# A layer norm's mean taken out by matrices on TensorE, its variance by ScalarE, in a routed mixture-of-experts kernel

### What does this kernel compute?

```python
# x: (8, 256, 128)
hidden = gelu(x @ down_W.T + down_b)                    # 32 wide
hidden = expert_of_domain(hidden) + domain_emb[idx]
z = hidden @ up_W.T + up_b + x
mu, var = z.mean(-1), ((z - mu) ** 2).mean(-1)
x = (z - mu) * rsqrt(var + 1e-5) * ln_gamma + ln_beta   # first norm
h = (x - x.mean(-1)) * rsqrt(x.var(-1) + 1e-5) * ln_g + ln_b
h = (h - h.mean(1)) * rsqrt(h.var(1) + 1e-8) * gamma(subject) + beta(subject)
gates, idx = top_k(softmax(h @ router_w), 2); gates /= gates.sum(-1)
y = sum_over_2(gates * (relu(h @ exp_w1[e] + exp_b1[e]) @ exp_w2[e] + exp_b2[e]))
return x + y
```

### What was edited?

The up-projection's weights get their row means subtracted on ScalarE (`centre_up`), and the residual is multiplied by a centring matrix instead of the identity, so that the sum in PSUM has no mean over features. ScalarE squares each block and accumulates the sums (`squares`), and the deviation comes from these sums. VectorE applies the first norm by one product per block and one addition for the group (`first_norm`). `choose` reads the logits from PSUM and compares the integer indices directly, `place` reduces straight to integers, and `style_affine` fuses two steps. `adapt` grows by 128 columns. The orders on VectorE change with the functions.

```diff
+            def centre_up():
+                for n, (src, out_c, r) in enumerate(((up_rep, up_rep_c, P), (up_ext, up_ext_c, A + 1))):
+                    if n:
+                        act.wait_ge(up_mean_done, n)
+                    sc.activation(junk[0:r, n, :], src, ACT.Copy, scale=-1.0 / D, accum_out=up_mean[0:r, n:n + 1]).then_inc(up_mean_done, 1)
+                    act.wait_ge(up_mean_done, n + 1)
+                    sc.activation(out_c[:, :], src, ACT.Identity, bias=up_mean[0:r, n:n + 1]).then_inc(cen_done, 1)
+
+            def squares(g):
+                act.wait_ge(up_done, g + 1)
+                if g == 0:
+                    act.wait_ge(cen_done, 2)
+                need(act, sq_done, TI * g)
+                for i in range(TI):
+                    sc.activation(junk[:, i, :], x0_ps(g, i // H, i % H), ACT.Square, accum_out=sum_sq[:, g, i:i + 1]).then_inc(sq_done, 1)
+
             def rstd_of(g, n):
-                act.wait_ge(var_done[n], g + 1)
-                sc.activation(lnv[:, g, n], mv[:, g, n, :, 1], ACT.Ln, bias=cols[:, COL_EPS:COL_EPS + 1]).then_inc(lnv_done[n], 1)
+                if n == 0:
+                    squares(g)
+                    act.wait_ge(sq_done, TI * (g + 1))
+                    sc.activation(lnv[:, g, n], sum_sq[:, g, :], ACT.Ln, bias=cols[:, COL_EPS:COL_EPS + 1], scale=1.0 / D)\
+                      .then_inc(lnv_done[n], 1)
+                else:
+                    act.wait_ge(var_done, g + 1)
+                    sc.activation(lnv[:, g, n], mv[:, g, :, 1], ACT.Ln, bias=cols[:, COL_EPS:COL_EPS + 1]).then_inc(lnv_done[n], 1)
...
             sc.preload_act_table(ACT.Gelu)
             act.wait_ge(ld_adapt, 16)
+            centre_up()
             act.wait_ge(zeros_done, 4)
...
-            def first_moments(g):
-                dve.wait_ge(up_done, g + 1)
-                moments(g, 0, lambda i: x0_ps(g, i // H, i % H))
-                dve.wait_ge(var_done[0], g + 1)
+            def first_norm(g):
+                dve.wait_ge(rstd_done[0], g + 1)
                 if g == 0:
                     dve.wait_ge(ld_style, 16)
                 for i in range(TI):
-                    v.scalar_tensor_tensor(xg[g % 2][:, i, :], x0_ps(g, i // H, i % H), mv[:, g, 0, i, 0:1], lng_bc,
-                                           ALU.subtract, ALU.mult).then_inc(centred, 1)
-
-            def affine(g):
-                dve.wait_ge(centred, TI * (g + 1))
-                dve.wait_ge(rstd_done[0], g + 1)
+                    last = v.scalar_tensor_tensor(x1[:, g, i, :], x0_ps(g, i // H, i % H), rstd[:, g, 0, i:i + 1], lng_bc,
+                                                  ALU.mult, ALU.mult)
+                last.then_inc(scaled, 1)
+                dve.wait_ge(scaled, g + 1)
+                v.tensor_tensor(x1[:, g], x1[:, g], lnb_bc[:, None, :].to_broadcast([P, TI, D]), ALU.add).then_inc(x1_done, 1)
...
-                v.tensor_copy(logits_sb[:, tiles, :], logit_ps(g)).then_inc(logits_taken, 1)
-                dve.wait_ge(logits_taken, g + 1)
                 for i in range(TI):
-                    last = v.max(top[:, g * TI + i, :], logits_sb[:, g * TI + i, :])
+                    last = v.max(top[:, g * TI + i, :], logit_ps(g)[:, i, :])
...
-                link(v.tensor_copy(top_f[:, tiles, :], top_i[:, tiles, 0:2]))
-                link(v.tensor_tensor(oh[:, tiles].rearrange("p n k e -> p (n k) e"),
-                                     iota_e[:, None, :].to_broadcast([P, 2 * TI, E]),
-                                     top_f[:, tiles, :].rearrange("p n k -> p (n k)")[:, :, None].to_broadcast([P, 2 * TI, E]),
-                                     ALU.is_equal))
+                for k in range(2):
+                    last = v.tensor_tensor(oh[:, tiles, k, :], iota_e[:, None, :].to_broadcast([P, TI, E]),
+                                           top_i[:, tiles, k, None].to_broadcast([P, TI, E]), ALU.is_equal)
+                link(last)
...
-                link(v.tensor_reduce(slot_f[:, tiles, :], at_k[:, tiles], AX_X, ALU.add))
-                v.tensor_copy(slot[:, tiles, :], slot_f[:, tiles, :]).then_inc(slot_done, 1)
+                with nc.allow_low_precision(reason="whole numbers below 2 ** 24, summed in float32"):
+                    v.tensor_reduce(slot[:, tiles, :], at_k[:, tiles], AX_X, ALU.add).then_inc(slot_done, 1)
...
             style_step(2, hyp_h, hyp1_ps, COL_HYP_B1, True)
-            first_moments(0)
             style_step(3, hyp_o, hyp2_ps, COL_HYP_B2, False)
-            affine(0)
+            first_norm(0)
             style_step(4, sty_h, sty1_ps, COL_STY_B1, True, HALF)
             second_moments(0)
...
             minus_mean(0)
-            first_moments(1)
             over_time(0)
-            affine(1)
+            first_norm(1)
             style_affine(0)
             second_moments(1)
-            first_moments(2)
             choose(0)
             minus_mean(1)
-            first_moments(3)
             place(0)
             over_time(1)
-            affine(2)
+            first_norm(2)
...
             def residual(g):
                 pe.wait_ge(ld_xt[min(g, 1)], 16)
-                need(pe, centred, TI * (g - 1))
+                need(pe, scaled, g - 1)
                 for c in range(GB):
                     for h in range(H):
-                        te.matmul(x0_ps(g, c, h), xT[:, g, (c * H + h) * P:(c * H + h + 1) * P], ident,
+                        te.matmul(x0_ps(g, c, h), xT[:, g, (c * H + h) * P:(c * H + h + 1) * P], centre,
                                   start=(c == 0 and h == 0), stop=False)
```

More of the change, by code:

```diff
@@ L76 @@
 ADAPT, ADAPT_N = packing([("down_T", A), ("up_rep", D), ("up_ext", D), ("experts", 4 * A), ("expert_b", A),
-                          ("domain_emb", A), ("cols", COLS), ("ident", P), ("eid", 4), ("pid", 1), ("iota_e", E)])
+                          ("domain_emb", A), ("cols", COLS), ("ident", P), ("centre", P), ("eid", 4), ("pid", 1), ("iota_e", E)])
 STYLE, STYLE_N = packing([("subj", SE), ("hyp_w1", P), ("hyp_w2", P), ("sty_w1", HALF), ("sty_w2", 2 * D),
@@ L111, in program @@
         ident = part(adapt_sb, ADAPT, "ident")
+        centre = part(adapt_sb, ADAPT, "centre")
         eid = part(adapt_sb, ADAPT, "eid")
@@ L160, in program @@
         hid = sb("hid", [P, G, S])
-        xg = [sb(f"xg_{i}", [P, TI, D]) for i in range(2)]
+        up_rep_c = sb("up_rep_c", [P, D])
+        up_ext_c = sb("up_ext_c", [A + 1, D])
+        up_mean = sb("up_mean", [P, 2])
+        junk = sb("junk", [P, TI, D])
+        sum_sq = sb("sum_sq", [P, G, TI])
         hn = [sb(f"hn_{i}", [P, TI, D]) for i in range(2)]
@@ L164, in program @@
         x1 = sb("x1", [P, G, TI, D])
-        st = sb("st", [P, G, 2, TI, 6])
-        mv = sb("mv", [P, G, 2, TI, 2])
+        st = sb("st", [P, G, TI, 6])
+        mv = sb("mv", [P, G, TI, 2])
         rstd = sb("rstd", [P, G, 2, TI])
@@ L177, in program @@
         aff_s = sb("aff_s", [P, G, GB])
-        aff_m = sb("aff_m", [P, G, GB])
         aff_b = sb("aff_b", [P, G, GB])
-        logits_sb = sb("logits_sb", [P, NT, E])
         top = sb("top", [P, NT, 8])
         top_i = sb("top_i", [P, NT, 8], U32)
-        top_f = sb("top_f", [P, NT, 2])
         gap = sb("gap", [P, NT])
@@ L194, in program @@
         at_k = sb("at_k", [P, NT, 2, E])
-        slot_f = sb("slot_f", [P, NT, 2])
         slot = sb("slot", [P, NT, 2], I32)
@@ L264, in program @@
         gexp_done, gln_done, beta_done = sem("gexp_done"), sem("gln_done"), sem("beta_done")
-        up_done, var_done = sem("up_done"), [sem("var1"), sem("var2")]
+        up_done, var_done = sem("up_done"), sem("var2")
         lnv_done, rstd_done = [sem("lnv1"), sem("lnv2")], [sem("rstd1"), sem("rstd2")]
-        nmr_done, centred, x1_done = sem("nmr_done"), sem("centred"), sem("x1_done")
+        up_mean_done, cen_done, sq_done = sem("up_mean_done"), sem("cen_done"), sem("sq_done")
+        nmr_done, scaled, x1_done = sem("nmr_done"), sem("scaled"), sem("x1_done")
         hn_done, hnT_done = sem("hn_done"), sem("hnT_done")
@@ L581, in style_step @@
                     v.tensor_scalar(out[:, :], ps, c, None, ALU.add).then_inc(style_ev, 1)
[L583 to L589, removed]
             def minus_mean(g):
                 dve.wait_ge(rstd_done[1], g + 1)
-                v.scalar_tensor_tensor(nmr[:, g], mv[:, g, 1, :, 0], -1.0, rstd[:, g, 1], ALU.mult, ALU.mult)\
+                v.scalar_tensor_tensor(nmr[:, g], mv[:, g, :, 0], -1.0, rstd[:, g, 1], ALU.mult, ALU.mult)\
                  .then_inc(nmr_done, 1)
-            def first_moments(g):
-                dve.wait_ge(up_done, g + 1)
-                moments(g, 0, lambda i: x0_ps(g, i // H, i % H))
-                dve.wait_ge(var_done[0], g + 1)
+            def first_norm(g):
+                dve.wait_ge(rstd_done[0], g + 1)
                 if g == 0:
@@ L602, in first_moments, with second_moments @@
                 for i in range(TI):
```

(52 more changed lines are left out.)

### What does the profiler show before the change?

How to read it: one execution, slowest core, us unless ns; L and a number is a source line. 1 busy time by engine, 2 the same in 40 slices (tenths; PEclk the granted TensorE clock), 3 DMA queues, 4 the chain that set the end, 5 groups by cost and what they waited for, 6 DMA issues and landing times.

```text
span 154.5 us, 3691 instructions
## 1 busy us (share of the span) xinstructions
PE 128.4 (83%) x987; PEld 104.4 (68%) x987; DVE 85.3 (55%) x406; ACT 75.0 (49%) x234; POOL 77.5 (50%) x93
## 2 busy tenths in 40 slices
PE   6679989979868767588999999999999999998000
PEld 2247756633533534478989999899999999997000
DVE  1964989999759496534444444344444444446703
ACT  3048373653642925054645666555555666665000
POOL 8830000005777757777777765555555555555500
PEclk9999999999999999999999999999999999999655
DMA  4924900000111116998999998878888888894461
GB/s 120 305 99 106 428 15 0 0 0 17 52 59 53 52 52 148 280 301 224 233 317 282 253 259 266 230 220 236 254 235 258 237 256 246 228 297 154 136 203 68
DMA packets 18003, 27.72 MB, mean 179 GB/s; under 512 B 2985, under 2 KB 10286, under 8 KB 17856
## 3 DMA queue, kind: packets, MB, share of 16 engines
q1 hardware_dynamic: 13312, 19.06, 44.5%
q10 hardware_dynamic: 2400, 4.20, 8.2%
q0 software_dynamic: 2272, 4.24, 7.6%
HBM read 21.60 MB, written 6.33 MB: 181 GB/s over the span
## 4 chain that ended last, share of the span: by engine, by line
PE 44%; DMA 19%; DVE 14%; POOL 10%; issue 7%; SPq 3%; ACT 1%; POOLq 0%
PE zb L981 19%; PE yb L992 19%; POOL rows L388 9%; DMA xrow<-rows 8%; DMA xT<-x_t 5%; PE tb L972 3%; DVE st L585 3%; DMA y<-ys 2%; DVE xg L603 2%; DMA ys<-ysb,xrow 2%; DMA rows<-packed_rows,slot 1%; DVE x L610 1%; DVE mv L588 1%; ACT hn L434 1%; SPq L316 1%
## 5 line engine op out<-in xcount | busy, mean ns | idle before, releaser
L516 ACT ACTIVATE act<-zb,wst 128x128 f32<-128x128 f32 x156 | 44.6, 369 | 34.8 <-PE zb L981 34.8
L399 POOL DMA_INDIRECT ys<-ysb,xrow x39 | 38.5, 987 | 29.2 <-DVE ysb L779 25.4
L388 POOL DMA_INDIRECT rows<-packed_rows,slot x32 | 31.0, 969 | 35.7 <-issue 34.3
L981 PE MATMUL zb<-hT,wst 128*128 128x128 f32 x312 | 41.5, 276 | 0.5 <-issue 0.2
L992 PE MATMUL yb<-w_sb,act 128*128 x312 | 41.2, 276 | 0.0
L981 PEld LDWEIGHTS zb<-hT,wst 128*128 128x128 f32 x312 | 37.9, 192 | 1.2 <-issue 1.2
L992 PEld LDWEIGHTS yb<-w_sb,act 128*128 128x128 f32 x312 | 37.9, 192 | 0.1
L773 DVE TENSOR_TENSOR yb<-yb,wst 128x128 f32<-128x128 f32 x39 | 11.4, 292 | 43.2 <-PE yb L992 43.2
L818 PE MATMUL tb<-warm_b 128*128 128x512 bf16 x99 | 24.8, 396 | 1.5 <-DVE warm_b L543 1.5
L818 PEld LDWEIGHTS tb<-warm_b 128*128 128x128 bf16 x99 | 9.5, 101 | 11.9 <-issue 1.9
L972 PE MATMUL tb<-adapt_sb,xrow 128*128 128x128 f32 x39 | 10.9, 278 | 1.9 <-DMA xrow<-rows 1.3
(11 more groups left out here) (154 smaller groups left out, 126.6 us busy)
## 6 DMA issues: line engine op xcount, KB each, us to landing
wst<-wpack SPq DMA_DIRECT2D x39, 322.0 KB, 3.9
xrow<-rows SPq DMA_DIRECT2D x39, 65.0 KB, 3.4
w_sb<-w ACTq DMA_DIRECT2D x1, 2048.0 KB, 7.6
y<-ys SPq DMA_DIRECT2D x4, 512.0 KB, 4.5
xT<-x_t SPq DMA_DIRECT2D x1, 768.0 KB, 7.9
result<-x ACTq DMA_DIRECT2D x3, 256.0 KB, 2.2
ys<-ysb,xrow POOLq DMA_INDIRECT x39, 4.1
rows<-blank ACTq DMA_DIRECT2D x8, 65.0 KB
```

The costliest lines, as they stand in the source:

```text
L388: gp.indirect_dma_start(out=rows.rearrange("q p c -> (q p) c"), out_offset=bass.IndirectOffsetOnAxis(ap=slot[:, i, k:k + 1].bitcast(U32), ...
L399: gp.indirect_dma_start(out=ys[:, :], out_offset=bass.IndirectOffsetOnAxis(ap=xrow[j % NX][:, D:D + 1].bitcast(U32), axis=0), in_=ysb[j % ...
L516: sc.activation(act_t[j % 2][:, f, :], zb[j % 2][:, f * P:(f + 1) * P], ACT.Relu, bias=b1[:, f:f + 1]).then_inc(act_a, 1)
L981: mm = te.matmul(zb[j % 2][:, f * P:(f + 1) * P], wst[j % NW][:, f * P:(f + 1) * P], hT[j % 2][:, :], start=True, stop=True)
```

### How long did it take before?

| What | Value |
|---|---|
| Time, median of 3 runs | 160.1 us (159.38 to 161.05) |
| The profiled execution's own time | 156.38 us |
| Its span | 154.5 us |
| Busy: TensorE matmul, VectorE, ScalarE, GpSimd | 128.4, 85.3, 75.0, 77.5 us |
| First statistics of group 0 on VectorE (bn_stats, then bn_aggr) | 0.89 us from 14.07, 0.38 us from 15.00 |
| Their logarithm and exponential on ScalarE | 0.30 us from 15.41, 0.20 us from 15.74 |
| Addition of two 128x512 tiles on VectorE (line 785), mean | 0.685 us |
| Copy of group 0's logits, cast of indices, cast of slots | 0.18 us from 29.59, 0.17 us from 30.97, 0.17 us from 34.65 |
| `choose` of group 0 ends (member, line 655) | 0.19 us from 31.43 |

### What happened to the run time?

Change in run time: +2.5%.

The changed kernel took 163.95 us in the median of 4 runs (160.77 to 165.97), the kernel before 159.74 us (158.41 to 161.05) beside it. The ratio is 1.025, with a 95% interval of 1.0132 to 1.0367: slower, by about 4 us (2.1 to 5.9 us by that interval). Ratios here leave out disturbed executions, so they need not equal the ratio of the medians. The profiled execution of the changed kernel took 162.59 us with a span of 160.7; that of before was a quick one (156.38 us against a median near 160), so the two spans lie further apart (6.2 us) than the times.

The account below looks back on a forecast made before the run. TensorE's 39 expert tiles, begun only after GpSimd's first sixteen scatters, were taken as the bound. About 2.5 us of four felt, about 0.3 given back, slots about 2.5 late: 162.7 us forecast, range 160.4 to 164.9.

Parts of the forecast that it names:

- main line: Whole kernel: group 0's slots come about 2.5 us late, giving 162.7 us; chance 0.62 of being slower by over 1%.
- The end follows group 0's slots, about one to one: TensorE's expert tiles, behind GpSimd's first sixteen scatters: the end moves with group 0's slots at about one to one.
- The deviation of group 0 waits for a table load and four squares and comes at 17.4 us; the norm ends 1.6 to 1.7 us late: ScalarE, then VectorE: squares start after 15.18 us and take 1.65; the norm ends near 19.4 instead of 17.72.
- Group 1's squares queue behind a normalisation, its first pass moves from 22 to 26 us: ScalarE holds group 1's squares behind group 0's normalisation, so VectorE's first pass over group 1 moves from about 22 to 26.
- The wait that was named: VectorE's first pass over group 1 waits for group 1's squares, queued on ScalarE behind group 0's normalisation.
- The router's product comes four microseconds later, at 31.2: TensorE: group 0's router product stands behind group 3's residual and nine warming products, about 31.2 us instead of 27.2.
- Of the four microseconds, 2.5 are felt at the choosing, and the slots come 2.5 late: VectorE was busy until 29.59 us before, so some 2.5 of four are felt; slots come about 2.5 late.
- Choosing gives back about 0.3: VectorE: shorter choosing gives back about 0.3 us; ScalarE's take-over of the rows and gates keeps the rest.
- Groups 1 to 3 have slack: Groups after group 0: claimed to have slack; no size given.

### Why was the prediction right?

Its main line held: the kernel got slower, 163.95 us where 162.7 was forecast, within the range of 160.4 to 164.9, because the work on the way to group 0's slots (the places at which its rows are written) came later although VectorE had less of it. The main cause is the order of two queues, and a fall of the clock behind the hole that it opens. VectorE's first pass over group 1 ends late (26.89 us), TensorE's written order puts the residual of group 3, which needs that pass, ahead of the router's product of group 0, and the product started at 32.49 us instead of 27.23. With the product put ahead of the residual, the holes on TensorE filled with products whose results are not used and group 2's squares moved behind group 1's normalisation on ScalarE, the kernel, with all the arithmetic of the change still in it, took 159.74 us beside 159.84 for the kernel before (ratio 1.0022, 0.9966 to 1.0078). That interval lies apart from the changed kernel's (1.0132 to 1.0367). The three were done together: the order alone (163.08 us) and the filling of the one hole alone (163.03 us) show no gain in time that is clear of the noise, and the squares' move alone was not run.

- *The end follows group 0's slots, about one to one.* In the main it held: the slots came 3.51 us late in the trace, the sixteenth scatter 4.23, the first expert tile 4.93. Of the last 0.70 us little can be said, since the trace of before had a quick stretch there: in the kernel with only the choosing rewritten it took 9.5 us from the last scatter to the first tile, before 9.05. The expert tiles then took 1.3 us more, with a granted clock of 0.84 from 60 to 70 us where the kernel before had 1.00.
- *The deviation of group 0 waits for a table load and four squares and comes at 17.4 us; the norm ends 1.6 to 1.7 us late.* The mechanism was right, the squares were a little cheaper: 1.27 us for four, reading of the sums and all, where 1.65 was taken from the normalisations. The deviation stood at 17.14, the norm at 19.02, 1.30 us late. (The forecast's own terms add up to 19.2 for the norm, 1.5 us late; it said 19.4.) On the table load the Trainium skill, page "ScalarE: Activation LUTs", section "What ACT_TABLE_LOAD costs", states about 1283 ns, and the trace agrees: 1.28 us in both kernels.
- *Group 1's squares queue behind a normalisation, its first pass moves from 22 to 26 us.* The time was right: it began at 25.76, and the residual of group 3 behind it moved from 23.23 to 27.03. The wait that was named is not the one that ended last. The squares did queue, but group 1's deviation stood at 25.41; VectorE was held until 25.72 by group 0's norm over time, which the change puts ahead of that pass and which itself had waited 2.10 us for TensorE's transposition, late with group 0's norm. That both waits end within 0.31 us of each other, and the time came out, is luck. By this trace the squares alone, done earlier, would not have let the pass begin sooner; no run tried it.
- *The router's product comes four microseconds later, at 31.2.* This term was mis-sized: it came 5.26 later, at 32.49. The forecast kept TensorE's pace and left out that its hole would grow to 2.97 us; behind it the granted clock was 0.66 from 28 to 33 us, and the residual, up-projection and the nine products of `keep_busy` took 5.46 us instead of 4.00. With twelve products in that hole and nothing else changed, the clock was 1.00 and the product came at 30.94; this kernel took 163.03 us.
- *Of the four microseconds, 2.5 are felt at the choosing, and the slots come 2.5 late.* VectorE's slack was about as forecast: of the product's 5.26 us 1.37 were not felt, where 1.5 of 4 had been put down. With the clock's part in it, choosing began 3.89 and the slots came 3.51 late. Without the clock's part, in the kernel with the filled hole, they came at 36.78, 1.96 late: less than forecast by half a microsecond.
- *Choosing gives back about 0.3.* It took 1.72 us (33.48 to 35.20) instead of 2.03, but from its start to group 1's normalisation on ScalarE, the next step on the way to the slots, only 0.15 was saved (1.99 us instead of 2.14): ScalarE was busy with group 0's rows and gates until then. Most of what came back, 0.21, is the cast of the slots that is gone. By itself, on the kernel before, the rewritten choosing and placing brought the slots 0.55 us forward, and the time stayed the same within what can be told (159.7 beside 160.1).
- *Groups 1 to 3 have slack.* This step was wrong for group 1. GpSimd (POOL) of the changed kernel, around the first scatter of group 1:

```profile
48.97 0.96 POOL L390 DMA_INDIRECT rows<-packed_rows,slot  x1 [0.30 <-issue]
50.73 0.96 POOL L390 DMA_INDIRECT rows<-packed_rows,slot  x1 [0.80 <-DVE packed_rows L690]
```

It waited 0.80 us for VectorE's last write of group 1, where 0.30 lies between two scatters that wait for nothing. In the kernel before that gap was already 0.43: group 1 had next to no slack, and a delay of both groups is felt in full.

What stays open is how much of the 4 us each part holds in the mean of many executions, and why the first norm's part alone, without the rewritten choosing, took 166.41 us. In single traces the clock behind the hole holds about 1.5 us of the slots' delay, and order and squares the most of the rest; but the clock also fell in other places from one execution to the next: its mean over a whole execution was 0.906 to 0.932 in the four of the changed kernel.

### What carries over to other kernels?

Work taken off a busy engine is worth nothing when the result then comes later: follow the first moment at which the next engine gets its input, not the sum of busy times. Where an engine runs in written order, look for what stands behind a wait that a change moves, though it doesn't need it. Here the router's product of group 0, which needs nothing of group 3, waited for group 3's residual, and the first pass over group 1 waited on VectorE for group 0's norm over time. And a new hole on TensorE is to be priced with the clock behind it, and filled or ordered away before the change is judged.

### What did the runs show of the hardware?

The clock does not follow the hole alone. A hole of 1.23 to 1.24 us at 18 us was there in the changed kernel, in the one whose later hole (24 to 27 us) was filled and in the one with only the order changed; the clock stayed at 1.00 behind it in the first two and was 0.50 from 20 to 24 us in the third. All three had the same work ahead of the hole. The Trainium skill, page "TensorE: Matmul & The Clock Gate", section "What's actually happening", states that the throttled state is half rate: the 0.50 here agrees.

The expert stage began at a lowered clock in most traces, the kernel with only the choosing rewritten among them (0.50 from 60 to 70 us), while the profiled execution of before had 1.00 there. In that kernel the first sixteen products that make the hidden layer of the experts took 3.76 us (1.71 and 2.05), before 2.03 (0.90 and 1.13). A difference of a microsecond or two between two single executions of this kernel can therefore be the clock's alone.

A square of a 128x128 block with an accumulated sum shows as two instructions, 0.28 and 0.20 us long, that overlap with their neighbours: four pairs took 1.27 us, less than four normalisations of the same size (1.65).
